# Three edits together in a one-core attention and spline kernel: the first query columns in two token halves, the local mask inside the second scores matmul, and the spline bits computed on GpSimd

## What was changed

1. Start: the first 256 query columns are computed for tokens 0 to 255 and then 256 to 511, so TensorE begins after two tiles are turned. ScalarE normalises and copies the tiles in pairs.
2. Mask: for the second to fourth block the second scores matmul takes `qmask`, whose 64 free rows hold the local flag of the query in row i, against `klo` or `klo_odd`, whose free 64 rows hold `outside`, the window of block i in row i. The flag matmuls of these blocks are gone. `qmask` is built by six ScalarE copies, six GpSimd memsets and six small DMAs; VectorE makes two copies a pair of heads where it made three, GpSimd one.
3. Spline: GpSimd computes the bits and rests beside VectorE's predicated copies; the copy of the last one-hot moves behind the reductions.

```diff
+QMASK_AT = {11: (1, 0), 12: (1, 1), 18: (2, 0), 20: (2, 1), 34: (3, 0), 36: (3, 1)}
...
+        qmask = pin("qmask", [P, NT - 1, HEADS, P], X_AT, F32R)
+        outside = pin("outside", [HD, T], B_AT + 2 * KB)
...
@@ SyncE
+            for i in range(1, NT):
+                sp.wait_ge(qmask_clear, 2 * i)
+                for par in range(2):
+                    row = (1 - par) * HD + i
+                    sp.dma_start(qmask[row:row + 1, i - 1, par::2, :].bitcast(F32),
+                                 local[par:HEADS:2, i * P:(i + 1) * P].bitcast(F32)).then_inc(qmask_rows[i], 16)
...
@@ GpSimd
+            def clear(i):
...
+                nc.gpsimd.memset(qmask[HD:P, i - 1, 0::2, :].bitcast(F32), 0.0).then_inc(qmask_clear, 1)
...
+                nc.gpsimd.memset(qmask[0:HD, i - 1, 1::2, :].bitcast(F32), 0.0).then_inc(qmask_clear, 1)
...
+            def mask_odd(j):
+                nc.gpsimd.tensor_copy(klo_odd[0:HD, j, :], outside[:]).then_inc(odd_masked, 1)
...
+            pool.wait_ge(scaled_ready, 1)
+            for n in range(4):
+                half = GRID / 2.0 / 2 ** n
+                rest = ubuf[:, 1] if n == 0 else ubuf[:, 6]
+                nc.gpsimd.tensor_scalar(ubuf[:, 2 + n], rest, half, half, ALU.is_ge, ALU.mult).then_inc(bits_ready, 1)
+                pool.wait_ge(bits_ready, 2 * n + 1)
+                nc.gpsimd.tensor_tensor(ubuf[:, 6], rest, ubuf[:, 2 + n], ALU.subtract).then_inc(bits_ready, 1)
+                pool.wait_ge(bits_ready, 2 * n + 2)
...
@@ ScalarE
-            for t in range(NT + 1):
-                if t < NT:
+            for pair in ((0, 1), (2, 3)):
+                for t in pair:
                     normalise(t, t)
-                if t >= 1:
+                for t in pair:
                     for hf in range(2):
-                        natural(T_X + 2 * (t - 1) + hf, xT, t - 1, hf, 6, 8)
+                        natural(T_X + 2 * t + hf, xT, t, hf, 6, 8)
...
+            def qmask_rest(i, par):
...
+                nc.scalar.copy(qmask[rows, i - 1, par::2, :],
+                               qstack[rows, par::2, i * P:(i + 1) * P].bitcast(F32)).then_inc(qmask_copied, 1)
...
@@ VectorE
-            def stack_lo(j):
+            def mask_even(j):
...
-                V.tensor_copy(klo_odd[HD:P, j, :], odd).then_inc(odd_kept, 1)
-                V.tensor_copy(klo_odd[0:HD, j, :], odd).then_inc(odd_kept, 1)
+                V.tensor_copy(klo_odd[HD:P, j, :], klo[HD:P, j, :].bitcast(F32)).then_inc(odd_kept, 1)
...
-                V.tensor_copy(klo[HD:P, j, :], klo[0:HD, j, :].bitcast(F32)).then_inc(lo_stacked, 1)
+                V.tensor_copy(klo[HD:P, j, :], outside[:]).then_inc(even_masked, 1)
...
-            dve.wait_ge(mm_taken, NT)
             V.tensor_reduce(gath[:, 1:2], tmm[:, 0, :], X, ALU.min)
             V.tensor_reduce(gath[:, 2:3], tmm[:, 1, :], X, ALU.max).then_inc(gath_ready, 1)
+            V.tensor_copy(ohT[:, NT - 1, :], psum[0:TILES, turn_bank(NT - 1), 0:P]).then_inc(mm_taken, 1)
...
-            chain.link(V.tensor_scalar(u, u, 0.0, 1.0 - 1e-6, ALU.max, ALU.min))
-            chain.link(V.tensor_scalar(n16, u, float(GRID), None, ALU.mult))
+            V.tensor_scalar(n16, u, 0.0, GRID * (1.0 - 1e-6), ALU.max, ALU.min).then_inc(scaled_ready, 1)
...
+            chain.link(V.tensor_scalar(ubuf[:, 7], n16, GRID / 2.0, None, ALU.is_ge))
             dve.wait_ge(rows_picked, NT)
...
-            while width:
-                bit = ubuf[:, 2]
-                chain.link(V.tensor_scalar(bit, n16, float(width), None, ALU.is_ge))
+            for n in range(4):
+                width = GRID >> (n + 1)
+                if n:
+                    dve.wait_ge(bits_ready, 2 * n + 1)
                 for table in range(2):
                     V.copy_predicated(entries[:, table, :, :, 0:width], mask,
                                       entries[:, table, :, :, width:2 * width]).then_inc(dve_step, 1)
-                chain.link(V.scalar_tensor_tensor(out=n16, in0=bit, scalar=-float(width), in1=n16, op0=ALU.mult,
-                                                  op1=ALU.add))
...
@@ TensorE
+            def early_hi(part, chunks):
+                at = slice(part * 2 * P, (part + 1) * 2 * P)
+                for c in chunks:
+                    for h in range(2):
+                        nc.tensor.matmul(psum[:, bank_of(A_Q), at], wcols(0)[:, h, c, 0:P], xT[:, 0, c, at],
+                                         start=part == 0 and c == 0 and h == 0, stop=False, skip_group_check=True)
...
+            turn_in(0)
+            turn_in(1)
+            pe.wait_ge(piece_lo, WQ + 1)
+            pe.wait_ge(t_lo, T_X + 2)
+            pe.wait_ge(t_hi, T_X + 4)
+            early_hi(0, range(4))
+            turn_in(2)
+            early_hi(0, range(4, NC))
+            turn_in(3)
+            pe.wait_ge(t_lo, T_X + 4)
+            early_lo(0)
+            pe.wait_ge(half_ready, 1)
+            early_second(0)
+            pe.wait_ge(t_hi, T_X + 8)
+            early_hi(1, range(NC))
+            pe.wait_ge(t_lo, T_X + 8)
+            early_lo(1).then_inc(proj_ready, 1)
+            early_second(1).then_inc(proj_ready, 1)
...
+                if i >= 1:
...
+                    nc.tensor.matmul(dst, qstack[:, h, at], kstack[:, h, :], start=True, stop=False)
+                    nc.tensor.matmul(dst, qmask[:, i - 1, h, :], (klo_odd if h % 2 else klo)[:, h // 2, :],
+                                     start=False, stop=True).then_inc(hs_ready, 1)
+                    return
...
-                spans = [(lo, hi) for lo, hi in ((0, i * P - P // 2), ((i + 1) * P + P // 2, T)) if hi > lo]
-                for n, (lo, hi) in enumerate(spans):
-                    last = i >= 1 and n == len(spans) - 1
-                    ins = nc.tensor.matmul(dst[:, lo:hi], flag[:, u % FLAGS, :], far[:, lo:hi], start=False, stop=last,
-                                           skip_group_check=True)
```

More of the change, by code:

```diff
@@ L116, in program @@
         late = pin("late", [P, 4, 2048], X_AT)
+        qmask = pin("qmask", [P, NT - 1, HEADS, P], X_AT, F32R)
+        xff = pin("xff", [P, D], B_AT + 2 * KB)[:]
+        outside = pin("outside", [HD, T], B_AT + 2 * KB)
+        over = pin("over", [P, HALF], B_AT + 16 * KB + 4 * (D + P))[:]
         klo_odd = pin("klo_odd", [P, NC, T], S_AT, F32R)
@@ L190, in program @@
         onehot = slot[:, 1, 1, 0:NT * TILES].rearrange("p (i t) -> p i t", i=NT)
[L192 to L195, removed]
+        gam = late[:, 3, 0:D]
+        bet = late[:, 3, D:2 * D]
         vflat = val[:].rearrange("p t e -> p (t e)")
         nval = NT * SLICE
-        wide = {NT - 2: late[:, 2, 0:D], NT - 1: late[:, 3, 0:D]}
-        ubuf = vflat[:, 0:3 * nval].rearrange("p (n i j) -> p n i j", n=3, i=NT)
+        wide = {NT - 2: late[:, 0, 0:D], NT - 1: late[:, 0, D:2 * D]}
+        ubuf = vflat[:, 0:8 * nval].rearrange("p (n i j) -> p n i j", n=8, i=NT)
         ohT = slot[0:TILES, 1, 1, HALF:HALF + NT * P].rearrange("p (i t) -> p i t", i=NT)
@@ L236, in program @@
         f_ready, fh_ready, k_stacked = sem("f_ready"), sem("fh_ready"), sem("k_stacked")
-        odd_kept, lo_stacked = sem("odd_kept"), sem("lo_stacked")
+        odd_kept, even_masked, odd_masked = sem("odd_kept"), sem("even_masked"), sem("odd_masked")
+        outside_step, outside_ready = sem("outside_step"), sem("outside_ready")
+        qmask_clear, qmask_copied = sem("qmask_clear"), sem("qmask_copied")
+        qmask_rows = [sem(f"qmask_rows{i}") for i in range(NT)]
         sq_ready, norm_part = sem("sq_ready"), sem("norm_part")
@@ L250, in program @@
         index_ready, rows_stored, scattered = sem("index_ready"), sem("rows_stored"), sem("scattered")
+        scaled_ready, bits_ready = sem("scaled_ready"), sem("bits_ready")
         gath_ready, rows_picked, picked = sem("gath_ready"), sem("rows_picked"), sem("picked")
@@ L310, in k_rows @@
         def k_rows(j):
-            return qf[:, j % 2, :] if j < NC - 1 else late[:, 3, 0:T]
+            return qf[:, j % 2, :] if j < NC - 1 else late[:, 2, 0:T]
         def consumed(eng, m):
@@ L435, in _ @@
             sp.dma_start(bet, beta.partition_broadcast(P)).then_inc(affine_full, 16)
+            sp.wait_ge(local_ready, 1)
+            for i in range(1, NT):
[4 more added lines that the diff above has]
+                                 local[par:HEADS:2, i * P:(i + 1) * P].bitcast(F32)).then_inc(qmask_rows[i], 16)
             for i in range(2):
@@ L523, in _ @@
             pool.wait_ge(far_ready, 1)
+            nc.gpsimd.memset(outside[:], 0.0).then_inc(outside_step, 1)
+            pool.wait_ge(outside_step, 1)
+            nc.gpsimd.affine_select(out=outside[:], in_=outside[:], compare_op=ALU.is_ge, fill=FAR, base=P // 2,
+                                    pattern=[[1, T]], channel_multiplier=-P).then_inc(outside_step, 1)
+            pool.wait_ge(outside_step, 2)
```

(140 more changed lines are left out.)

## The computation

```python
# x: (1, 512, 1024)
q = layernorm(x) @ wq.T                       # first stage of the kernel
...
# local attention: 16 heads of 64, blocks of 128 queries
scores = einsum('nhbqd,nhbkd->nhbqk', qb, kb) / sqrt(d)
scores = where(valid, scores, -1e9)           # keys in [i*128 - 64, (i+1)*128 + 64)
# the 62 queries of largest norm, the first and the last see every key
ctx = ctx.at[bn, bh, idx].set(g_ctx)
...
# spline layer, per token, 16 values of the chosen tile
u = clip((x_slice - mn) / (mx - mn + 1e-8), 0, 1 - 1e-6)
gi = clip((u * 16).astype(int32), 0, 15)
b, s = spline_bases[tile, j, gi], spline_slopes[tile, j, gi]
delta = (b + s * (u*16 - gi)) * output_scale[tile]
```

## Where the time went without the edit

| what | before |
|---|---|
| median of three runs | 1248.84 us |
| the profiled execution: its own time, its span | 1251.18 us, 1249.4 us |
| busy: TensorE, its weight load, VectorE, ScalarE, GpSimd | 1203.8, 1003.3, 765.1, 499.9, 85.6 us |
| chain of waits, share of TensorE | 90% |
| stretch 0 to 20 us: TensorE busy, GpSimd busy | 7.83, 11.61 us |
| stretch 1140 to 1160 us: TensorE, VectorE, ScalarE busy | 20.00, 18.83, 13.11 us |
| stretch 1160 to 1180 us: the same | 19.78, 15.13, 15.73 us |
| stretch 1180 to 1200 us: the same | 19.52, 15.40, 14.71 us |
| eight value matmuls of 64 columns in the chain | 0.84 us |
| one 128x2048 cast on ScalarE, mean | 1.919 us |

### One profiled run, no edit

One profiled execution on the slowest core, in us unless ns is written; L12 is line 12 of the kernel. 1 busy time (PEld: TensorE's weight loads), 2 busy tenths in 40 slices (PEclk: granted clock), 3 DMA queues, 4 the chain that ended last, 5 costly groups with the idle time before them and its releaser, 6 DMA issues.

```text
span 1249.4 us, 14726 instructions
## 1 busy us (share of the span) xinstructions
PE 1203.8 (96%) x5874; PEld 1003.3 (80%) x5874; DVE 765.1 (61%) x1049; ACT 499.9 (40%) x717; POOL 85.6 (7%) x141
## 2 busy tenths in 40 slices
PE   6999999999999999999999999999999999999982
PEld 4888888878888888888888888888778888789971
DVE  5332258885765756747657567543455347788887
ACT  4321334454433532443435325402223225567761
POOL 3000000000000000000000000000010011413421
PEclk9999999999999999999999999999999999999995
DMA  5222021232142141331421421331423200100001
GB/s 206 73 98 99 1 101 60 109 135 102 35 169 101 39 164 68 102 125 45 145 92 36 166 102 68 136 116 53 173 79 113 90 35 34 34 1 18 19 1 34
DMA packets 16581, 105.45 MB, mean 84 GB/s; under 512 B 2432, under 2 KB 2560, under 8 KB 4736
## 3 DMA queue, kind: packets, MB, share of 16 engines
q1 hardware_dynamic: 16224, 104.48, 23.3%
q0 software_dynamic: 288, 0.02, 0.1%
HBM read 102.38 MB, written 2.11 MB: 84 GB/s over the span
## 4 chain that ended last, share of the span: by engine, by line
PE 90%; DVE 5%; ACT 2%; POOL 1%; issue 1%; DMA 0%; POOLq 0%; DVEq 0%; ACTq 0%
PE psum L1669 53%; PE psum L1813 23%; PE psum L2059 4%; PE psum L2043 2%; PE psum L1766 2%; PE psum L2010 1%; PE psum L2015 1%; PE psum L2020 1%; PE psum L1679 1%; PE psum L2023 1%; PE psum L1970 1%; PE psum L1704 0%; POOL slot L515 0%; ACT slot L571 0%; DVE xs L1538 0%
## 5 line engine op out<-in xcount | busy, mean ns | idle before, releaser
L1669 PE MATMUL psum<-slot,xT 128*128 128x512 f32 x1776 | 450.5, 391 | 0.9 <-issue 0.9
L1669 PEld LDWEIGHTS psum<-slot,xT 128*128 128x128 f32 x1776 | 332.6, 188 | 69.4 <-issue 1.3
L1669 PE MATMUL psum<-xT,slot 128*128 128x512 f32 x744 | 172.3, 392 | 0.6 <-POOL slot L515 0.6
L1813 PE MATMUL psum<-slot,qT 128*128 128x512 f32 x680 | 163.7, 392 | 2.3 <-DVE slot L1088 1.3
L1669 PEld LDWEIGHTS psum<-xT,slot 128*128 128x128 f32 x744 | 138.9, 188 | 30.0 <-POOL slot L515 1.0
L1813 PEld LDWEIGHTS psum<-slot,qT 128*128 128x128 f32 x680 | 126.5, 188 | 28.8 <-issue 3.3
L1813 PE MATMUL psum<-slot,qs 128*128 128x512 f32 x504 | 118.4, 390 | 0.0
L658 ACT CAST slot<-slot_raw 128x2048 fp32r<-128x2048 f32 x39 | 74.9, 1919 | 100.2 <-PE psum L1669 55.9
L1813 PEld LDWEIGHTS psum<-slot,qs 128*128 128x128 f32 x504 | 94.5, 188 | 19.6
L1669 PE MATMUL psum<-xslot,xT 128*128 128x512 f32 x240 | 93.6, 390 | 0.0
L1088 DVE TENSOR_TENSOR slot<-slot_raw,slot 128x2048 fp32r<-128x2048 f32 x39 | 89.0, 2287 | 4.8 <-ACT slot L658 3.6
(11 more groups left out here) (241 smaller groups left out, 1429.9 us busy)
## 6 DMA issues: line engine op xcount, KB each, us to landing
slot_raw<-in_keys_dram SPq DMA_DIRECT2D x25, 1024.0 KB, 4.7
slot_raw<-in_values_dram SPq DMA_DIRECT2D x17, 1024.0 KB, 4.8
xslot_raw<-in_values_dram SPq DMA_DIRECT2D x15, 1024.0 KB, 4.8
xslot_raw<-in_keys_dram SPq DMA_DIRECT2D x7, 1024.0 KB, 4.9
xres<-in_x_dram SPq DMA_DIRECT2D x8, 512.0 KB, 4.3
raw<-in_wq_dram SPq DMA_DIRECT2D x4, 1024.0 KB, 6.5
raw<-in_wk_dram SPq DMA_DIRECT2D x4, 1024.0 KB, 4.8
raw<-in_wv_dram SPq DMA_DIRECT2D x4, 1024.0 KB, 4.8
```

The costliest lines, as they stand in the source:

```text
L1669: ins = nc.tensor.matmul(dst, st(a), mov(c), start=first and n == 0, stop=last and n == 2, skip_group_check=shared)
L1813: ins = nc.tensor.matmul(psum[:, bank0 + m, :], q_part(f, a, c, m), half_rows(k_buf(g, (K_LO if b else K_HI)[f]), c), start=first and b == ...
```

## A guess before measuring

The prediction took TensorE to hold the chain of waits from 20 to about 1201 us, then VectorE the end. Start 3.2, mask 6.0 and end 1.6 us sum to 10.8 us saved: 1238.0 us, range 1234.0 to 1243.0 in 8 of 10 cases.

## Measured

New time over old: 0.9955, so close to no change.

Nine runs of the changed kernel have a median of 1245.78 us (1242.87 to 1246.12), nine runs of the kernel before beside them 1251.11 us (1248.76 to 1252.2). The ratio is 0.9955, with a 95% interval of 0.9946 to 0.9964: by it 5.6 us are saved where 10.8 us were forecast.

What follows compares the result with a forecast made beforehand.

Steps and rivals of the forecast that it cites:

- The start: First query matmuls, released by the low half of tile 0 at about 14.6 us instead of 20.03: 3.2 us saved.
- the slow pace: TensorE's slow beginning in the first query matmuls, counted as some 2.5 us lost within the start's estimate.
- The mask: Loop, blocks two to four: flag matmuls of 7.7 us leave TensorE, a step falls from about 2.0 to 1.83 us; 6 us saved.
- the busiest stretch: VectorE in the loop: 1.88 us a step (18.83 of 20 us) against about 1.6 on average, so part comes back as waits.
- ScalarE's six new copies: Mask copies of 1 us each in the loop, some of which were expected to come back as waits.
- The end: Predicated pairs: GpSimd takes over bits and rests, some 1.9 us leave, 0.3 us may be held back; 1.6 us saved.
- The way to the other side: Mask saves nothing, six copies stall the loop a us each, GpSimd loses 1 us at the end: 1252.6 us; chance of slower 0.03.

## Review

### Why the kernel gained half of what was forecast

The main cause: the 7.7 us of flag matmuls taken off TensorE gave the full change's loop of 64 heads only 1.2 us (131.3 to 130.1 us from first to last head), because VectorE, which has a maximum and routing operations to do in each step, is about as late as TensorE was for half of each block. With the mask part alone, the twelve steps from head 28 to head 40 took 24.18 us as before, and the last fifteen 30.26 us against 30.25. With VectorE relieved in both kernels (routing of the first three blocks on an eighth of the columns) these stretches fell from 24.17 to 21.81 and from 29.65 to 28.18 us, the change shortened the loop by 5.8 us, and the kernel by 10.9 us instead of 5.6. A second, smaller cause is TensorE's clock: in both traces of the full change it fell behind a pause, which cost the loop 1.5 us against the kernel with the mask part alone (128.6 us), where the pause was as long and the clock stayed up.

- Direction: right. The kernel is 5.6 us faster (ratio 0.9955, 0.9946 to 0.9964). The time, 1245.78 us, lies above the range, which ended at 1243.0 us. Of the 7.8 us between it and the forecast of 1238.0 us, 2.3 us are the base: the forecast was counted from 1248.84 us, the median of three runs, and nine runs of the kernel before have the median 1251.11 us (last section). The other 5.5 us are saving that did not come.
- The start, forecast 3.2 us by beginning the first query columns with half the tokens: 3.5 us between two traces that begin at the slow pace, 3.0 us between two that begin at the fast one. Right in size and mechanism, with two terms off that nearly cancelled: the slow pace cost 1.6 us (two traces of the same start) where 2.5 us were counted, and a half matmul took 0.12 us, from start to start, where 0.115 was; the first one started at 14.88 us for 14.6.
- The mask, forecast 6 us of the 7.7 us that leave TensorE: this is the step that failed. With the mask part alone the kernel gained 2.1 us. The prices of the matmuls were right, a step without VectorE's burst of routing fell from 2.0 to 1.79 us. The step that was wrong spread VectorE's load over long stretches: "about 1.6 us a step" on average, "1.88 us in its busiest stretch" of 20 us, beside a step of 1.83 us, and from that only "part comes back as waits", 1.7 us of 7.7 together with ScalarE's copies. By its own figures the busiest stretch left nothing to win. There VectorE, with the gaps between its dependent operations, needs 13.26 / 6 = 2.2 us a step, and its bursts of six such steps begin at heads 28, 44 and 60. In the kernel before this was hidden: VectorE fell 1.3 us behind TensorE (six maxima in 13.28 us, their scores matmuls in 11.96 us), the three score banks let TensorE run on without a pause, and VectorE caught up in the next six steps. A faster TensorE comes further ahead, runs out of banks and pauses. It keeps the lead won in the quiet half of the second block (1.4 us from the maximum of head 16 to that of head 24) and wins nothing from there to that of head 40 (32.3 us before, 32.5 with the mask part alone).
- The second part of the same step, ScalarE's six new copies: they were counted as some waits of 1 us. One of them, at head 34, stands right behind VectorE's longest reduction (1.9 us), and TensorE paused for 1.7 us. The pause by itself cost nothing that VectorE had not cost already: with the six copies moved into the first block it became two of 0.74 and 0.95 us, and heads 32 to 48 took 32.04 us, as they did with the pause in one piece at full clock. In the full change TensorE then ran at 0.53 to 0.58 of its clock for 3.6 us, and these heads took 33.62 us. That cost was in no term of the forecast. Moving the copies brought the kernel from 1245.8 to 1244.8 us (ratio 0.9957 against 0.9955, not told apart). What the copies cost beyond their place was not measured.
- The end, forecast 1.6 us: 0.2 us for the one-hot copy moved behind the reductions, 0.9 us for the bits on GpSimd, 1.1 us in all. The term was mis-sized: a bit and a rest cost GpSimd 0.43 + 0.32 us and two hand-overs, 0.92 us, where VectorE's gap for them was 0.39 us. The eight operations form a chain of their own that is longer than the copies beside it, so VectorE waited 0.5 us for the third pair, where 0.3 us had been allowed; the three gaps between the pairs shrank from 1.18 to 0.6 us in all. The Trainium skill, page "GPSIMD Engine Reference", section "Engine selection", rates GpSimd about half as fast for operations with two inputs and about equal for those with one. The trace differs on both: 0.32 against 0.22 us for the rest of 128x64 (two inputs), and a wider gap, 0.43 against 0.20 us, for the bit (one input; GpSimd's also multiplies). The measured times decide.
- The way to the other side (VectorE's and ScalarE's bursts already set the step, the mask saves nothing and the copies stall the loop by a us each) described the mechanism that came true in part: the mask alone saved 2.1 us of 7.7. The copies did not stall it by a us each.

What stays open: why the pause after head 35 was followed by the slow clock in both traces of the full change and not in the one with the mask alone; and what holds back the last 1.9 us of the 7.7 when VectorE is relieved. The chain of waits points to two operations of ScalarE of 1.24 us a block, but no run took them away.

### What to carry to other kernels

Before counting work taken off the busiest engine, read the second engine in short windows of a few steps (there are three score banks here to bridge a delay), and take the time between its recurring operations and not its busy time: VectorE was busy for 12.6 us of 13.3, and from head 28 to head 40 the mask alone won nothing. Put a new operation on a third engine away from the second one's longest operation: here it made one pause of 1.7 us instead of two short ones, and in two of three traces with that pause the clock fell behind it. When small dependent operations move to a slower engine, sum them as a chain against the work that is to hide them.

### What the runs showed of the hardware

- A pause of TensorE of 1.7 us was followed by 3.6 us at a granted clock of 0.53 to 0.58, the 1.2 GHz level, in two of two traces of the full change; four transposes then took 1.00 us against 0.44 and eight value matmuls 1.60 against 0.84. The low clock cost the loop 1.5 us. The Trainium skill, page "TensorE: Matmul & The Clock Gate", section "The HAM clock gate", describes these two levels and the fall after idle time. The trace agrees on the levels: within the stretch, windows of 1 us read 0.50. On the fall the traces differ: with the mask part alone the clock stayed at 1.00 behind a pause of the same 1.7 us, and it also stayed there in the loop whose longest pause was 0.95 us (ScalarE's copies moved into the first block).
- The first matmuls run at one of two paces, by execution and not by kernel. With the start unchanged, the sixteen of 512 columns behind the turns took 6.18 us in the trace of the kernel before and 3.92 us in that of the kernel with the mask part alone, though the granted clock of the rows reads 1.00 in both. The timeline of that second one:

```profile
20.10 3.92 PE L1759 MATMUL psum<-xT,slot 128*128 128x512 f32 x16 [0.68 <-ACT xT L620]
```

  With the token halves the same two paces came, 2.05 or 1.19 us for the first eight. At the first head of the loop the fast traces are 1.85 and 2.2 us ahead of the slow ones of the same start, which is most of the spread between the runs of one kernel: the runs of the mask part alone fall into 1246.5 to 1246.7 us and 1248.5 to 1249.3 us. Three runs are too few for a base here: two of the first three lay in the lower group, and six more brought the median from 1248.84 to 1251.11 us.
